# A graph network's dense count matrix: the target column outermost, the source bin innermost

**Profiler page.** One profiled execution on the slowest core, in us unless ns is written; L12 is line 12 of the kernel. 1 busy time (PEld: TensorE's weight loads), 2 busy tenths in 40 slices (PEclk: granted clock), 3 DMA queues, 4 the chain that ended last, 5 costly groups with the idle time before them and its releaser, 6 DMA issues. The chain is left out here.

```text
span 1404.8 us, 33191 instructions
## 1 busy us (share of the span) xinstructions
PE 1059.1 (75%) x8958; PEld 736.0 (52%) x8958; DVE 1124.2 (80%) x5331; ACT 820.1 (58%) x2545; POOL 919.1 (65%) x1154
## 2 busy tenths in 40 slices
PE   0216666656577999996959898889898899888754
PEld 0100000000036989894637677768777677766642
DVE  8758898989887777546558988988898989898667
ACT  5256666667630010011437987887887978788633
POOL 1057776666567777776048888888888888888510
PEclk9755555555556999996555977886787968799655
DMA  8010000000001000000145554555555545555801
GB/s 292 0 30 18 18 22 16 19 17 16 17 17 25 19 23 19 22 15 11 62 117 132 147 141 135 145 142 137 142 141 138 148 134 148 134 143 146 67 1 23
DMA packets 95072, 110.21 MB, mean 78 GB/s; under 512 B 27153, under 2 KB 79020, under 8 KB 94892
## 3 DMA queue, kind: packets, MB, share of 16 engines
q0 software_dynamic: 35584, 56.95, 18.3%
q1 hardware_dynamic: 57516, 42.80, 10.1%
q10 hardware_dynamic: 1792, 8.36, 1.5%
HBM read 63.40 MB, written 18.79 MB: 59 GB/s over the span
## 5 line engine op out<-in xcount | busy, mean ns | idle before, releaser
L979 POOL DMA_INDIRECT row_ring<-target_rows,rec_ring x464 | 449.3, 968 | 106.0 <-issue 76.2
L541 POOL DMA_INDIRECT edge_records<-record_ring,row_i x416 | 412.4, 991 | 128.8 <-issue 127.9
L524 PE MATMUL ps_counts<-dst_hot,src_hot 128*128 128x500 bf16 x416 | 201.4, 588 | 137.8 <-issue 95.8
L524 PEld LDWEIGHTS ps_counts<-dst_hot,src_hot 128*128 128x128 bf16 x416 | 28.6, 104 | 310.1 <-ACT src_hot L576 197.5
L1028 PE MATMUL ps_sum<-row_ring,edge_weight 128*128 128x65 f32 x928 | 184.9, 333 | 1.8 <-DVE sum_slots L1129 1.4
L1047 ACT ACTIVATE turn<-ps_turn 128x512 bf16<-128x512 bf16 x232 | 138.0, 595 | 81.1 <-PE ps_turn L994 77.7
L1055 ACT ACTIVATE by_src<-neg,score 128x128 f32<-128x128 bf16 x464 | 159.8, 393 | 37.9 <-DVE hidden_relu L1120 35.8
L1003 PE MATMUL ps_hid<-parts_of_pair,turn 128*128 128x145 bf16 x1392 | 178.8, 263 | 2.3 <-DVE hidden_sum L1103 2.3
L733 DVE TENSOR_SCALAR dst_hot<-iota_cols,column_in_window 128x500 bf16<-128x500 f16 x416 | 145.0, 389 | 42.1 <-issue 42.1
L1103 DVE TENSOR_TENSOR hidden_sum<-ps_hid,row_ring 128x290 f32<-128x290 f32 x232 | 106.1, 457 | 80.4 <-PE ps_hid L1005 44.6
L1041 ACT ACTIVATE edge_weight<-by_src,shift 128x128 f32<-128x128 f32 x464 | 157.6, 387 | 3.8 <-DVE shift L1136 3.8
(11 more groups left out here) (238 smaller groups left out, 2250.4 us busy)
## 6 DMA issues: line engine op xcount, KB each, us to landing
parts_of_pair<-source_parts SPq DMA_DIRECT2D x232, 108.8 KB
edge_records<-pad_records ACTq DMA_DIRECT2D x8, 986.0 KB, 10.6
rec_ring<-edge_records SPq DMA_DIRECT2D x58, 136.0 KB
row_ring<-target_rows,rec_ring POOLq DMA_INDIRECT x464
edge_records<-record_ring,row_i POOLq DMA_INDIRECT x416, 2.2
attr_ring<-in_attr SPq DMA_DIRECT2D x26, 112.0 KB
target_rows<-target_values SPq DMA_DIRECT2D x5, 522.5 KB, 3.8
x_nodes<-in_x SPq DMA_DIRECT2D x1, 700.0 KB
```

The source lines that it names most:

```text
L524: last = nc.tensor.matmul(ps_c[s][:], src_hot[:, s, j, :], dst_hot[:, s, j, :], start=(j == 0), stop=(j == 1))
L541: pool.indirect_dma_start(table[:, :], bass.IndirectOffsetOnAxis(ap=row_i[:, t:t + 1], axis=0), ring[:, j % SLOTS, k, :], None).then_inc(s ...
L979: pool.indirect_dma_start(rows[:, t, :], None, qtable[:, :], bass.IndirectOffsetOnAxis(ap=rec[:, t, 0:1].bitcast(I32), axis=0)).then_inc(g ...
```

**Timings so far.**

| | us |
|---|---|
| median of 3 runs | 1408.12 (1407.76 to 1409.47) |
| the profiled execution, its own time | 1406.58 |
| its span in the profile | 1404.8 |
| PE / PEld busy | 1059.1 (75%) / 736.0 (52%) |
| DVE busy | 1124.2 (80%) |
| ACT / POOL busy | 820.1 (58%) / 919.1 (65%) |

**Task.**

```python
def gcn_conv(x, W, b, src, dst, n_nodes):
    h = x @ W
    deg = segment_sum(ones, dst, n_nodes) + 1.0
    dinv = rsqrt(deg)
    msg = h[src] * (dinv[src] * dinv[dst])[:, None]
    agg = segment_sum(msg, dst, n_nodes)
    agg = agg + h * (dinv * dinv)[:, None]
    return agg + b

def reference(x, src, dst, edge_attr, ...):
    h = maximum(layernorm(x), 0)
    h = relu(gcn_conv(h, W0, b0, ...)); h = relu(gcn_conv(h, W1, b1, ...))
    x = x + gcn_conv(h, W2, b2, ...)
    h = maximum(layernorm(x), 0)
    return x + edge_attention_and_gru(h, edge_index, edge_attr, ...)
```

**Modification.**

`adj` is laid out with the target column outermost and the source bin innermost: the count of (bin b, target c) moves from column b x 3145 + c to column c x 25 + b. The one-hot of a pair is numbered the same way, so its 500 counts go to one run of 500 columns that begins at 25 x the window's start; before they went to 25 runs of 20 columns. A weight of the degree count and of the convolutions was a run of 128 columns; now it is 128 columns that lie 25 elements (50 bytes) apart. The two copies that set the diagonal write with the same step. The matrix holds the same values, and the number of instructions of each kind stays the same.

```diff
@@ -38,7 +38,7 @@
 HC = NB * W
 NWIN = -(-N // W)
 AC = N + W
-ACOLS = (NB * AC + P) // 2 * 2
+ACOLS = NB * AC + NB * AC % 2
 LEAD = 4
 HW = H1 + 1
 QL = HW + D
@@ -517,7 +517,7 @@
         assert NB % SC == 0
 
         ps_src, ps_dst = (t[:].rearrange("p (j r) -> p j r", j=2) for t in ps_turned)
-        columns = adj[:, 0:NB * AC].rearrange("p (b c) -> p b c", c=AC)
+        columns = adj[:, 0:NB * AC].rearrange("p (c b) -> p b c", b=NB)
 
         def count(s):
             for j in range(2):
@@ -629,7 +629,7 @@
                 pe.wait_ge(added, NP)
                 for m in range(NB):
                     for b in range(NB):
-                        last = nc.tensor.matmul(ps_deg[:, m:m + 1], adj[:, b * AC + m * BN:b * AC + m * BN + P], keep["onesb"][:],
+                        last = nc.tensor.matmul(ps_deg[:, m:m + 1], columns[:, b, m * BN:m * BN + P], keep["onesb"][:],
                                                 start=(b == 0), stop=(b == NB - 1))
                 last.then_inc(deg_counted, 1)
                 pe.wait_ge(bins_found, 1)
@@ -647,7 +647,7 @@
                             for b in range(NB):
                                 if m == 0 and (b == 0 or b >= NB - 2):
                                     pe.wait_ge(finished, done + (NB - 2 if b == 0 else b + 1))
-                                last = nc.tensor.matmul(ps_agg[u][:], adj[:, b * AC + m * BN:b * AC + m * BN + P], h_in[:, b, :, :],
+                                last = nc.tensor.matmul(ps_agg[u][:], columns[:, b, m * BN:m * BN + P], h_in[:, b, :, :],
                                                         start=(b == 0), stop=(b == NB - 1))
                             last.then_inc(gathered, 1)
                         if 1 <= m <= NB:
@@ -709,20 +709,20 @@
                 ch.link(nc.vector.scalar_tensor_tensor(lo_s[:], bin_t[:], float(-BN), ps_src, ALU.mult, ALU.add))
                 nc.vector.memset(win_i[:], 0)
                 ch.link(nc.vector.tensor_scalar(w_all[:], ps_w[:], 1.0, None, ALU.mult))
-                nc.vector.tensor_copy(win_i[0:1, LEAD:LEAD + NP], w_all[0:1, :])
+                nc.vector.tensor_scalar(win_i[0:1, LEAD:LEAD + NP], w_all[0:1, :], float(NB), None, ALU.mult)
                 starts = w_all[:].unsqueeze(1).to_broadcast([P, 2, NP])
                 ch.link(nc.vector.tensor_tensor(idx_s[:], ps_dst, starts, ALU.subtract))
                 ch.link(nc.vector.tensor_scalar(far[:], idx_s[:], float(W), 2048.0, ALU.is_ge, ALU.mult))
                 ch.link(nc.vector.tensor_tensor(idx_s[:], idx_s[:], far[:], ALU.add))
-                ch.link(nc.vector.scalar_tensor_tensor(idx_s[:], bin_t[:], float(W), idx_s[:], ALU.mult, ALU.add))
-                step = AC + BN
-                ch.link(nc.vector.tensor_copy(adj[:, 0:(NB - 1) * step].rearrange("p (b c) -> p b c", c=step)[:, :, 0:BN],
+                ch.link(nc.vector.scalar_tensor_tensor(idx_s[:], idx_s[:], float(NB), bin_t[:], ALU.mult, ALU.add))
+                step = BN * NB + 1
+                ch.link(nc.vector.tensor_copy(adj[:, 0:(NB - 1) * step].rearrange("p (b c) -> p b c", c=step)[:, :, 0:BN * NB:NB],
                                               keep["identb"][:, 0:BN].unsqueeze(1).to_broadcast([P, NB - 1, BN])))
                 last = (NB - 1) * step
-                ch.link(nc.vector.tensor_copy(adj[:, last:last + BN], keep["identb"][:, 0:BN]))
+                ch.link(nc.vector.tensor_copy(adj[:, last:last + BN * NB:NB], keep["identb"][:, 0:BN]))
                 v.sem_inc(diagonal, 1)
 
-                load = Loads(v, "window", N - 1, 16)
+                load = Loads(v, "window", (N - 1) * NB, 16)
                 for i in range(NP + 2):
                     if i % 16 == 0:
                         at = load(win_i, i + LEAD - 2)
@@ -736,8 +736,8 @@
                         v.wait_ge(counted, i - 1)
                         if i >= 3:
                             v.wait_ge(added, i - 2)
-                        win = columns[:, :, bass.ds(at[i % 16], W)]
-                        nc.vector.tensor_tensor(win, win, ps_c[(i - 2) % R][:].rearrange("p (b c) -> p b c", c=W), ALU.add).then_inc(added, 1)
+                        win = adj[:, bass.ds(at[i % 16], HC)]
+                        nc.vector.tensor_tensor(win, win, ps_c[(i - 2) % R][:], ALU.add).then_inc(added, 1)
                     if i >= 20 and (i - 20) % 17 == 0:
                         prepare()
                 v.wait_ge(added, NP)
@@ -753,7 +753,7 @@
                     ch_far.link(nc.vector.tensor_scalar(key_i, ps_dst, float(-(-(1 << 16) // W)), None, ALU.mult))
                     ch_far.link(nc.vector.tensor_scalar(key_i, key_i, 16, None, ALU.logical_shift_right))
                     ch_far.link(nc.vector.scalar_tensor_tensor(col, key_i, float(-W), ps_dst, ALU.mult, ALU.add))
-                    ch_far.link(nc.vector.scalar_tensor_tensor(col, bin_t[:], float(W), col, ALU.mult, ALU.add))
+                    ch_far.link(nc.vector.scalar_tensor_tensor(col, col, float(NB), bin_t[:], ALU.mult, ALU.add))
                     ch_far.link(nc.vector.tensor_scalar(col, col, 2048.0, None, ALU.add))
                     ch_far.link(nc.vector.tensor_scalar(far[:], far[:], 1.0, None, ALU.min))
                     ch_far.link(nc.vector.scalar_tensor_tensor(key[:], key_i, 1.0, far[:], ALU.add, ALU.mult))
@@ -780,8 +780,8 @@
                         last.then_inc(far_hots, 1)
                         v.wait_ge(far_counted, done)
                         for w in range(n):
-                            win = columns[:, :, bass.ds(at + w * W, W)]
-                            last = nc.vector.tensor_tensor(win, win, ps_c[w][:].rearrange("p (b c) -> p b c", c=W), ALU.add)
+                            win = adj[:, bass.ds(at * NB + w * HC, HC)]
+                            last = nc.vector.tensor_tensor(win, win, ps_c[w][:], ALU.add)
                         last.then_inc(far_added, 1)
                         v.wait_ge(far_added, done)
```

**After the run.** The edit cost 2.5% of the run time.

| | before | after |
|---|---|---|
| median of 4 executions, us | 1408.42 | 1443.31 |
| ratio, 95% interval | | 1.0248 (1.023 to 1.0266) |
| span in the profile, us | 1404.8 | 1441.6 |

A forecast was written before the change was run, and what follows sets the result against it. It took counting to be bound by DVE and the weight load to decide. 1408 us + 2 (diagonal's copy) - 1 (addition) + 40 (degree count's loads) + 18 (convolutions) gave about 1467 us, 8 times in 10 between 1412 and 1536.

The forecast's parts named there:

- The addition gains next to nothing from one run of 500 columns: In counting, writing one run instead of 25 short ones gains 0 to 10 ns per addition, 0 to 2 us over 208.
- The diagonal's copy costs 2 us more: The copy setting the diagonal, 3000 columns in 951 ns, falls to about one ns a column when stepped, some 2 us more.
- The degree count's load leaves 27 ns: In the degree count, 625 strided loads take 107 ns at one column a cycle, 50 us more; 40 us in the sum.
- In the convolutions 10 to 28 us are lost: Loads mostly hide under 80 ns of streaming; matmul spacing gains 5 to 15 ns, or up to 40 ns (75 us) if unhidden.
- All of it lies on the path: Load losses count in full, as POOL's scatters are done by about 660 us, before the node stage ends.
- The sum: Whole kernel: 1408 + 2 - 1 + 40 + 18 = about 1467 us.
- the two load terms: Strided weight loads: 40 us more in the degree count, allowing for partly fast ones, and 18 us more in the convolutions.

**Why the direction was right and the sizes were not.**

The prediction was 1467 us, 59 us more than before; the kernel took 1443 us, 35 us more. The main cause of the 35 us is the weight load of the degree count: 625 loads of 128 columns that lie 50 bytes apart take 67 ns each instead of 27 ns, and with one moving column a matmul nothing covers them. With that one read made strided and the matrix laid out as before, the kernel took 1434.27 us against 1410.41 us, 24 of the 35 us.

- **The addition gains next to nothing from one run of 500 columns.** Right. The argument was that a contiguous addition of 290 columns takes 457 ns, one of 500 in runs of 20 takes 665 ns, and the difference is one nanosecond a column. After the change it takes 664 ns.
- **The diagonal's copy costs 2 us more.** Wrong in size: it was put at about one nanosecond a column, with no row of a stepped write behind it. The copy of 3000 columns went from 0.95 to 6.92 us, 2.3 ns a column, and with the copies alone made strided the kernel took 1416.49 us against 1410.41 us, 6 us more.
- **The degree count's load leaves 27 ns, because 50 bytes apart it can't take several columns at a time.** Right in kind, too large in size. The assumption of one column a cycle at 1.2 GHz gave 107 ns and 50 us, of which 40 us were put in the sum. Measured: 67 ns and 24.6 us. 128 columns in 67 ns are still 1.6 columns a cycle of 1.2 GHz, so the load doesn't fall back to one at a time. Nor does every step slow it: in a kernel whose degree count read its weights at other steps, a load took 27 ns at a step of 4 bytes, 34 ns at 8 bytes and 62 ns at 16, 32 and 64 bytes. The load isn't paced by TensorE's clock: with 64 moving columns in the convolutions the strided loads were spaced 67 ns at a granted clock of 0.99 and at 0.51.
- **In the convolutions 10 to 28 us are lost, as a matmul's spacing gains 5 to 15 ns.** Wrong: 4 us. The spacing of 93 ns was worked out from the length of the stage and still had part of the transposes and of the tiles' starts in it; inside a chain of 25 it was 82 to 83 ns before and after, just over the 80 ns of 192 columns at one a cycle of 2.4 GHz, and a load of 67 ns fits under it. Only the load between the first and second matmul of a chain is bare: 47 ns more in the mean over 69 chains (the first two tiles of each layer form one chain of 50), 3.3 us. Nearly all of the rest is a clock that rose later: the first 50 matmuls took 0.9 us longer. With the convolutions' weights alone made strided the kernel took 2.7 us more (1.3 to 4.1). With 64 columns in place of 192 the cover is gone, and the spacing at 2.4 GHz is 29 ns with the old layout and 67 ns with the new one.
- **All of it lies on the path.** Right. The reason given held: POOL's last scatter started at 686.6 us after the change, well before the attention at 754.4 us. The reason that mattered was not in the prediction: DVE had no slack at the count. It waited 24.66 us for the degree count, where before its own 15.4 us of work had just filled the count's 17 us.
- **The sum** was 24 us too high: the degree count (40 us for 24.6) and the convolutions (18 us for 4) together 29 us too high, the copy 4 us too low, and about 1 us for the addition's gain. The range of 1412 to 1536 us held the measured time because it was wide, not because the two load terms were sized well.

The Trainium skill, Advanced Engine Details and Errata, SBUF Cachelines, says that SBUF has 16-byte lines and that at least two hits on a line are needed to absorb its latency. The trace agrees on where the cost stops growing: with the degree count's loads taken at steps of 16, 32 and 64 bytes, one hit on a line, a load took 62 ns each time. It agrees less on the two hits: at a step of 8 bytes, two hits on a line, a load took 34 ns and not the 27 ns of a step of 4 bytes.
The Trainium skill, SBUF — State Buffer, in the passage on cachelines under "Door 1: The DMA port swizzle", reads the same line as 8 bf16 that one can stride for free. The measurement differs and decides: a step of 8 elements costs the load 62 ns in place of 27 ns.
The Trainium skill, TensorE: Matmul & The Clock Gate, Weight-path perf modes — Fast Weight Load (FWL) and DoubleRow, lists the fast weight load's read pattern as "packed or strided". The runs fit that: even at step 32 a load of 128 columns took 62 ns at a granted clock of 0.50, less than the 107 ns of 128 columns at one a cycle.

**What to carry to other kernels.**

Before a layout makes a stationary operand strided, ask what streams behind each load: here a load of 67 ns cost about 2 ns a matmul behind 192 columns, and 40 ns behind one. Take a spacing from the starts inside one chain, not from a stage's length divided by its matmuls. A copy that was too short to notice (0.95 us) can become seven times as long (6.92 us) when it writes at a step of 50 bytes, and where it stands at the head of a chain nothing gives it back.

**What the runs showed of the hardware.**

- A weight load of 128 bf16 columns, each with a matmul of one column behind it, at a granted clock of 0.50: 27 ns at steps of 1 and 2 elements, 34 ns at 4, 62 ns at 8, 16 and 32, and 67 ns at 25. Whether the 27 ns are the load's own or a floor of the pair was not tried; that step 25 costs 5 ns more than 32 was seen, not explained.
- At a step of 25 elements the load takes 67 ns at 1.2 as at 2.4 GHz: with 64 moving columns the spacing was 67 ns at a granted clock of 0.51 and of 0.99.
- DVE's copy of 600 bf16 columns to steps of 1, 2, 4 and 8 elements took 465, 820, 1481 and 2802 ns, and at 16 and 32 stayed at 2654 and 2754 ns: among these powers of two it too stops growing at 16 bytes. The kernel's own copy of 3000 columns cost less a column, 0.3 ns contiguous and 2.3 ns at step 25, against 0.8 ns and, at step 32, 4.6 ns. So step 25 is no dearer there than step 4 is in the copies of 600 (2.5 ns). The shape of the access differs too, and which of the two makes the difference was not tried.
- With 64 columns and strided loads (spacing 67 ns) the convolutions ran at a granted clock of 0.99 for 6.8 us and of 0.50 to 0.51 from there to their end; with 64 columns and contiguous loads (spacing 29 ns at 2.4 GHz) at a mean of 0.77; with 192 columns and strided loads (spacing 82 ns) at 1.00 once it had risen. PE was shown busy 198 of the 201 us of the first of these stages and 131 of the 169 us of the second. Why the clock stayed down in the first was not tried.
